# Integer roundings in the feed-forward, late key stores between head loads, and block maxima in halves, in a two-layer decoder kernel

## The chip, the cores and the metric

One core of a Trainium2 chip runs the whole program in one launch. TensorE (PE), VectorE (DVE), ScalarE (ACT), GpSimd (POOL) and SyncE (SP, which here only issues transfers) each follow their own instruction list and wait for one another on semaphores. The metric is the device time of one execution in microseconds; a median of three executions stands for a kernel.

## The reference

Two decoder layers with a layer norm after each of six blocks, on x (2 x 512 x 256) with a context of 2 x 1024 x 256. Layer 0: self-attention across the heads, cross attention with rotary embedding, and a feed-forward whose activations and weights are rounded. Layer 1: causal self-attention with spectrally normalised weights, cross attention, and a mixture of eight experts with capacity. The part that the change touches most:

```python
def act_qdq(x):                      # 16 bit
    scale = max(max(|x|) / 32767, 1e-12)
    return clip(round(x / scale), -32768, 32767) * scale
x = act_qdq(x)
up = act_qdq(x @ lpbq_dequant(w_up).T)        # lpbq: 4 bit, blocks of 32
gate = act_qdq(x @ lpbq_dequant(w_gate).T)
sig = clip(round(sigmoid(gate) * 65536), 0, 65535) / 65536
gate = act_qdq(gate * sig)
o = act_qdq(gate * up)
return o @ lpbq_dequant(w_down).T
# layer 1, for W_qkv (256 x 768) and W_proj (256 x 256):
v = W @ u;  v = v / |v|;  u2 = W.T @ v;  u2 = u2 / |u2|
W_used = sigma_param / (v . W u2) * W
```

## The kernel before, in words

The program is written out per engine; the order of an engine's work is the order of its code, and semaphores (`sg(...)`) tie the engines together. Four attention passes run through one scheme, `attend`: two cross-attention passes (`passes[0]`, `passes[1]`, one for each batch, `full`), and later two causal ones. A cross pass has 16 heads in 8 pairs; each head has four row tiles of 128 x 1024 scores. For a tile PE makes the scores, DVE adds the mask and takes the row extreme (L1487), ACT takes the exponent (L1143), PE turns the result (L775), ACT and DVE copy it (L1028, L1497), PE multiplies with the values, and once per head PE turns the head's result back (L797). The pairs 1 to 6 of a cross pass are a hardware loop on each engine (`over_pairs`).

SP loads a head's query and key parts (`head`, L387) when the scores of the head two before it are done. While the first pass runs, POOL prepares the second pass's query and key parts (`late_rope`, `late_split`, L1846) and its mask (`late_mask`, L332), and `store_late` (L447, L452) writes these parts to memory, from where the second pass's heads are loaded. The second pass begins with `normalise_heads` of the first; behind it, at the end of pair 0, DVE takes the maxima of the weights' blocks of 32 (`block_scales` for w_up and w_gate), from which POOL dequantises beside the pass (`beside_second`).

The feed-forward works on six chunks f of 128 x 1024: PE multiplies (`gate_up`, gates first, then ups, two halves each), ACT copies out (`gu_out`), DVE takes each chunk's maximum (`amax`), and a scale is made across the partitions (`scale_of`: DVE reduces, PE spreads through a matmul with ones, `amax_spread`, DVE finishes). Rounding is adding and subtracting a large float, `MAGIC`. The gate is scaled on ACT (L1203), taken back to a whole number on POOL (L1910), put through the sigmoid on ACT (L1227), rounded and clamped on POOL (L1916, L1917) and multiplied on DVE (L1613); the second product is at L1628, with the up part rounded on POOL (L1926, L1927). `hidden_rounded` rounds the result on DVE for the down projection. The spectral norms (`sn_product`, `spectral`, `sn_norms`) lie between these steps on DVE and PE, and POOL scales the weights at the end (L1929, L1930).

## Time and profile before

| | us |
|---|---|
| median of 3 executions | 968.32 (966.98 to 968.80) |
| the profiled execution | 965.59 |
| its span, first to last instruction | 963.8 |
| PE busy | 761.4 (79%) |
| DVE busy | 698.9 (73%) |
| ACT busy | 463.2 (48%) |
| POOL busy | 268.7 (28%) |

The profiled execution is 2.73 us below the median; 1.79 us of its time lie outside the span. The shares are means over stages with different limits: the two cross passes lie from about 200 to 486 us, the feed-forward from 510 to 640, the causal passes from 668 to 792.

### The profile page before, as it was taken

The numbers are of one execution on the slowest core, as the hardware profiler recorded it, in microseconds if no ns is written. First come the engines' busy times: TensorE is split into PE (matmuls) and PEld (weight loads), VectorE is DVE, ScalarE is ACT, GpSimd is POOL, SyncE is SP. The second block draws the span as 40 slices with busy tenths as digits, with TensorE's granted clock in tenths as the row PEclk, the third lists the DMA queues.
The fourth block names the chain that finished last, engine by engine and source line by source line (L and its number), as shares of the span: only waits on it lengthen the run. The fifth ranks groups of instructions, "written<-read, shape, count | busy, mean of one in ns | idle before, by whom it ended". The sixth has DMA issues, their size and how long they took to land.

```text
span 963.8 us, 13756 instructions
## 1 busy us (share of the span) xinstructions
PE 761.4 (79%) x4334; PEld 485.5 (50%) x4334; DVE 698.9 (73%) x1378; ACT 463.2 (48%) x797; POOL 268.7 (28%) x245
## 2 busy tenths in 40 slices
PE   5687787689999888999987961497999988999370
PEld 2556555345555555555553431364555545677160
DVE  4999997678888798888848478855888864234225
ACT  0111121268888776888832363026888862222320
POOL 0633623714554700530004185310000000000304
PEclk9899998799999999999997985699999999999775
DMA  8110110621011640111020002447211100000323
GB/s 306 56 44 1 44 34 28 225 80 36 29 34 37 231 137 25 37 37 37 13 88 0 1 0 87 137 144 247 89 58 53 56 9 1 1 1 1 118 90 98
DMA packets 52405, 66.25 MB, mean 69 GB/s; under 512 B 4036, under 2 KB 44196, under 8 KB 51844
## 3 DMA queue, kind: packets, MB, share of 16 engines
q1 hardware_dynamic: 51584, 63.54, 20.1%
q0 software_dynamic: 768, 2.10, 0.7%
q8 instruction: 26, 0.43, 0.2%
q14 instruction: 23, 0.19, 0.1%
q10 hardware_dynamic: 4, 0.00, 0.0%
HBM read 42.56 MB, written 19.92 MB: 65 GB/s over the span
## 4 chain that ended last, share of the span: by engine, by line
PE 53%; DVE 25%; ACT 10%; issue 6%; DMA 2%; POOL 2%; SPq 2%; ACTq 0%; DVEq 0%; POOLq 0%
PE psum L567 36%; PE psum L775 14%; DVE R L244 4%; ACT R L1143 4%; DVE R L1376 4%; DVE R L252 3%; ACT R L1028 3%; DVE small L1564 2%; PE psum L797 2%; DVE R L1628 1%; DVE R L1613 1%; DVE X L1350 1%; DVE stats L1343 1%; SPq L452 1%; DVE X L1338 1%
## 5 line engine op out<-in xcount | busy, mean ns | idle before, releaser
L1143 ACT ACTIVATE R<-R,negm 128x1024 f32<-128x1024 f32 (+4 forms) x256 | 213.4, 852 | 29.9 <-DVE negm L1487 14.6
L775 PE MATMUL psum<-ident_s,R 128*128 128x128 f32 x1344 | 192.6, 276 | 29.5 <-ACT R L1028 14.7
L1028 ACT ACTIVATE R<-psum 128x512 f32<-128x512 f32 (+3 forms) x275 | 140.6, 516 | 124.3 <-PE psum L567 92.9
L775 PEld LDWEIGHTS psum<-ident_s,R 128*128 128x128 f32 x1344 | 156.7, 142 | 76.5 <-ACT R L1143 46.6
L1497 DVE COPY R<-psum 128x512 f32<-128x512 f32 (+1 forms) x192 | 122.9, 640 | 3.6 <-PE psum L775 3.4
L567 PE MATMUL psum<-qks 96*128 96x512 bf16 (+3 forms) x384 | 116.2, 359 | 6.7 <-DMA qks<-k_parts 3.3
L1885 POOL COPY vst<-R 128x128 f32<-128x128 f32 (+2 forms) x64 | 18.1, 285 | 304.3 <-PE psum L567 242.1
L567 PE MATMUL psum<-R,vst 128*32 128x512 f32 x768 | 102.1, 604 | 0.0
L1487 DVE CUSTOM_DVE_ANT_0 R<-psum,R 128x1024 f32<-128x1024 f32 x64 | 77.9, 1220 | 19.1 <-issue 11.5
L567 PE MATMUL psum<-R 128*128 128x128 f32 (+2 forms) x448 | 82.8, 340 | 1.0 <-ACT R L1028 0.9
L567 PEld LDWEIGHTS psum<-qks 96*128 96x128 bf16 x384 | 32.6, 98 | 85.3 <-DVE negm L1487 51.7
L1484 DVE CUSTOM_DVE_ANT_0 R<-psum,causal_s 128x128 f32<-128x128 f32 (+3 forms) x128 | 59.6, 485 | 18.0 <-issue 15.5
L567 PEld LDWEIGHTS psum<-R 128*128 128x128 f32 x448 | 61.8, 195 | 18.0 <-issue 13.2
L567 PE MATMUL psum<-R,ident_s 128*128 128x256 f32 x256 | 58.7, 389 | 14.6 <-DVEq L1339 8.2
L1788 POOL TENSOR_TENSOR rstd<-small 128x4 f32<-128x4 f32 x12 | 16.3, 1355 | 174.4 <-DVE small L1357 174.3
L567 PEld LDWEIGHTS psum<-R,ident_s 128*128 128x128 f32 x256 | 49.3, 195 | 23.9 <-DVE R L252 10.4
L1028 ACT ACTIVATE work<-psum 128x512 f32<-128x512 f32 x64 | 38.3, 598 | 34.6 <-PE psum L567 33.6
L1095 ACT ACTIVATE R<-R 128x256 f32<-128x256 f32 x8 | 3.3, 416 | 100.3 <-DVE R L1381 100.3
L1487 DVE CUSTOM_DVE_ANT_0 R<-psum,xT_s 128x1024 f32<-128x1024 f32 x32 | 39.1, 1221 | 10.2 <-issue 7.5
L567 PE MATMUL psum<-wqkv,xT_s 128*128 128x384 f32 (+1 forms) x96 | 36.5, 515 | 11.4 <-DMA R<-in_L_bout 9.0
L1487 DVE CUSTOM_DVE_ANT_0 R<-psum,cs 128x1024 f32<-128x1024 f32 x32 | 39.0, 1220 | 8.7 <-issue 8.7
L1666 DVE TENSOR_REDUCE small<-psum 128x1 f32<-128x1024 f32 x8 | 9.8, 1225 | 45.2 <-PE psum L567 45.2
(271 smaller groups left out, 1214.9 us busy)
## 6 DMA issues: line engine op xcount, KB each, us to landing
qks<-q_parts SPq DMA_DIRECT2D x64, 96.0 KB
qks<-k_parts SPq DMA_DIRECT2D x32, 192.0 KB
R<-in_ctxT SPq DMA_DIRECT2D x2, 2048.0 KB, 7.7
R<-in_W SPq DMA_DIRECT2D x2, 2048.0 KB, 11.1
qks<-k_parts SPq DMA_DIRECT2D x32, 96.0 KB
q_parts<-R SPq DMA_DIRECT2D x7, 384.0 KB, 2.6
R<-in_attn_mask SPq DMA_DIRECT2D x1, 2048.0 KB, 9.0
R<-in_ctx SPq DMA_DIRECT2D x1, 2048.0 KB, 8.3
```

What stands on the lines that cost most here:

```text
L244: return eng.tensor_tensor(prodA.rearrange("p (h g d) -> p h g d", h=H, g=H)[:, h0:h1], q[:, h0:h1].unsqueeze(2).broadcast_to([P, n, H, HD ...
L252: return eng.tensor_tensor(prodB.rearrange("p (g h d) -> p g h d", g=H, h=H)[:, :, h0:h1], esc.rearrange("p (h g) -> p g h", h=H)[:, :, h0 ...
L567: return pe.matmul(o, l, r, start=a, stop=z, skip_group_check=True)
L775: m = pe.transpose(ps[bank][:, k * P:k * P + P], prob_of(p, j)[:, (k0 + k) * P:(k0 + k) * P + P], ident[:])
L797: m = pe.transpose(ps[7][:, q * P:q * P + P], otT[:, q * P:q * P + P], ident[:])
L1028: return act.activation(o, i, ACT.Copy)
L1143: act.activation(prob_of(p, j)[:, 0:w], tneg[j % 4][:, 0:w], ACT.Exp, bias=negm[:, j % 4:j % 4 + 1], scale=-1.0).then_inc(sg("exped"), 1)
L1376: link(dve.tensor_reduce(ssc, prodA.rearrange("p (n d) -> p n d", d=HD), AX, ALU.add))
L1484: m = dve.tensor_tensor_reduce(tneg[j % 4][:, 0:w], ps[b0][:, 0:w], mk, 1.0, HUGE, ALU.add, ALU.min, negm[:, j % 4:j % 4 + 1])
L1487: m = dve.tensor_tensor_reduce(tneg[j % 4], score_pair[j % 2], mk, 1.0, HUGE, ALU.add, ALU.min, negm[:, j % 4:j % 4 + 1])
L1497: dve.tensor_copy(pT[j // 4][:, k0:k0 + nk, (j % 4) * P:(j % 4) * P + P], ps[bank][:, 0:nk * P].rearrange("p (k q) -> p k q", k=nk))\
L1564: return dve.tensor_reduce(scl(c), src, AX, ALU.max, apply_absolute_value=True)
```

## The change

The two factors of the feed-forward's products become 16-bit integers, written by the engines as they scale: the gate by ACT (`g16`, no POOL step after it), the clamped sigmoid by POOL (`s16`), the rounded gate product by ACT (`gs16`), the up part by POOL in one operation in place of two (`u16`). DVE multiplies the integers to float with a product of two tensors. The rounding for the down projection is split: ACT scales and adds `MAGIC` chunk by chunk, DVE subtracts.

The spectral norms move: POOL makes the products with u, ACT sums their rows, PE multiplies the weights with the vectors behind all gate and up matmuls, a matmul with ones sums over the partitions, ACT takes the sums, and POOL makes powers and factors on all 128 partitions. Two one-column activations load ACT's sigmoid and exponent tables ahead of their use. The down weights are turned ahead of the fourth scale, and the first half of the up part's scale stands ahead of the last gate product.

In the first cross pass each `store_late` follows a pair of head loads; in the second, DVE's loop is written out and the block maxima are taken in halves in pairs 1 to 3.

```diff
+g16 = [(R1[:, 6144 + 512 * f:6656 + 512 * f] if f < 4 else R3[:, 1024 + 512 * f:1536 + 512 * f]).bitcast(I16)
+       for f in range(FC)]
+s16 = [ffn_g[:, f, 512:1024].bitcast(U16) for f in range(FC)]
+gs16 = [ffn_g[:, f, 0:512].bitcast(I16) for f in range(FC)]
+u16 = [R3[:, 512 * f:512 * f + 512].bitcast(I16) for f in range(FC)]
...
-def over_pairs(eng, body, p):
-
-    if not p["full"]:
+def over_pairs(eng, body, p, unrolled=False):
+
+    if not p["full"] or unrolled:
...
-    for n in range(6):
-        sp.wait_ge(sg("part_last"), 6 + n + 1)
-        store_late(n)
+        if i >= 2:
+            sp.wait_ge(sg("part_last"), 6 + i - 2 + 1)
+            store_late(i - 2)
...
-    sp.wait_ge(sg("scaled"), 4)
+    sp.wait_ge(sg("gs_rounded"), FC)
...
+        pe.wait_ge(sg("sn_v"), 2 * w + 2)
+        for a in range(0, n, P):
             for c in range(KC):
-                m = mm(ps[4 + a // 384][0:1, 0:e - a], vv[:, c:c + 1], wt[:, c, a:e], c == 0, c == KC - 1)
+                m = mm(ps[7][:, at + a // P:at + a // P + 1], wt[:, c, a:a + P],
+                       small[:, 8 + 2 * w + c:9 + 2 * w + c], c == 0, c == KC - 1)
...
-        if n == 6:
-            pe.wait_ge(loaded["l1"], 80)
-            spectral(0)
-        if n == 2 * FC - 1:
-            spectral(1)
...
+    spectral(0)
+    spectral(1)
+    amax_spread(2)
+    weights_transposed(6, ((2, KC, FC),))
+    amax_spread(3)
...
+    pe.wait_ge(sg("sn_squared"), 1)
+    mm(ps[7][:, 16:28], ones[:], small[:, 28:40], True, True).then_inc(sg("sn_summed"), 1)
...
+    load(small[:, 24:25], t["L1_sigma_qkv"].unsqueeze(0).broadcast_to([P, 1]), "ffn")
+    load(small[:, 25:26], t["L1_sigma_proj"].unsqueeze(0).broadcast_to([P, 1]), "ffn")
...
+    def gate_int(f):
+        act.activation(g16[f], ffn_g[:, f, :], ACT.Copy, scale=scl(INV + 2)).then_inc(sg("g_int"), 1)
+
+    def row_sum(n, src, dst):
+        act.activation(src, src, ACT.Copy, accum_out=small[:, dst:dst + 1]).then_inc(sg(n), 1)
+
+    act.wait_ge(sg("consts_on_chip"), 1)
+    act.activation(small[:, 473:474], ones[:, 0:1], ACT.Sigmoid)
     for n in range(2 * FC):
         gu_out(n)
+    for k in range(4):
+        act.wait_ge(sg("sn_product"), k + 1)
+        row_sum("sn_v", R3w[:, 768 * k:768 * k + 768] if k < 2 else R3w[:, 1024 + 256 * k:1280 + 256 * k], 8 + k)
+    for n in range(3):
         gu_out(2 * FC + n)
     act.wait_ge(sg("scaled"), 2)
+    gate_int(0)
+    gu_out(2 * FC + 3)
     for f in range(FC):
+        act.wait_ge(sg("g_int"), f + 1)
+        act.activation(ffn_s[:, f, :], g16[f], ACT.Sigmoid, scale=scl(SCL + 2)).then_inc(sg("sigmoid"), 1)
+        if f < 4:
             gu_out(2 * FC + 4 + 2 * f)
+        if f + 1 < FC:
+            gate_int(f + 1)
+        if f < 4:
             gu_out(2 * FC + 5 + 2 * f)
+    act.wait_ge(sg("sn_ready"), 2)
+    copy(small[:, 12:20], ps[7][:, 0:8]).then_inc(sg("sn_copied"), 1)
+    wT_out(6, (2,))
+    act.wait_ge(sg("scaled"), 4)
+    for f in range(FC):
+        act.activation(gs16[f], ffn_s[:, f, :], ACT.Copy, scale=scl(INV + 3)).then_inc(sg("gs_rounded"), 1)
     for m_ in range(KC):
         act.wait_ge(sg("xproj_ready"), m_ + 1)
         copy(xwqk[:, m_, :], ps[4 + m_][:, 0:D]).then_inc(sg("xproj_copied"), 1)
+    act.activation(small[:, 474:475], ones[:, 0:1], ACT.Exp)
+    act.wait_ge(sg("sn_summed"), 1)
+    for k, (a, e) in enumerate(((16, 18), (18, 20), (20, 26), (26, 28))):
+        act.activation(small[:, 480 + a:480 + e], ps[7][:, a:e], ACT.Copy, accum_out=small[:, 12 + k:13 + k])\
+            .then_inc(sg("sn_norms"), 1)
+    act.wait_ge(sg("scaled"), 5)
+    for i in range(NT):
+        o = ffn_u[:, :, i * P:i * P + P]
+        scaled(o, o, 4).then_inc(sg("h_rounded"), 1)
...
+    def block_max(w, g0, g1):
+
+        wn = wnat(w).rearrange("p r n -> p (r n)").rearrange("p (g n) -> p g n", n=QB)
+        link(dve.tensor_reduce(bsc[:, w, 0, g0:g1], wn[:, g0:g1, :], AX, ALU.max, apply_absolute_value=True))
...
-                if j == 7 and first and p is passes[1]:
-                    dve.wait_ge(loaded["ffn"], 16 * 4)
-                    block_scales(0)
-                    block_scales(1)
-        over_pairs(dve, body, p)
+                if p is passes[1] and 1 <= i <= 3 and j in (3, 7):
+                    step = 2 * (i - 1) + j // 4
+                    if step == 0:
+                        dve.wait_ge(loaded["ffn"], 16 * 4)
+                    if step % 3 < 2:
+                        block_max(step // 3, 24 * (step % 3), 24 * (step % 3) + 24)
+                    else:
+                        block_scales(step // 3)
+        over_pairs(dve, body, p, p is passes[1])
...
+    block_max(2, 0, 48)
     block_scales(2)
-    sn_product(0)
-    sn_product(1)
...
+    def up_amax(f):
         dve.wait_ge(sg("gu_copied"), 2 * FC + 2 * f + 2)
         link(amax(AMXU + f, ffn_u[:, f, :]))
+
+    def gated(f):
+        dve.wait_ge(sg("s_int"), f + 1)
+        link(TT(ffn_s[:, f, :], g16[f], s16[f], ALU.mult))
+        link(amax(AMX + f, ffn_s[:, f, :]))
+
+    for f in range(FC - 1):
+        up_amax(f)
+        gated(f)
+    up_amax(FC - 1)
+    scale_begin(AMXU, FC)
+    gated(FC - 1)
+    scale_end(1, scl(SCL))
...
-        link(dve.scalar_tensor_tensor(ffn_u[:, f, :], ffn_g[:, f, :], MAGIC, ffn_u[:, f, :],
-                                      ALU.subtract, ALU.mult))
+        link(TT(ffn_u[:, f, :], gs16[f], u16[f], ALU.mult))
...
-        rounded(o, o, 4).then_inc(sg("hq_ready"), 1)
+        dve.wait_ge(sg("h_rounded"), i + 1)
+        TS(o, o, MAGIC, None, ALU.subtract).then_inc(sg("hq_ready"), 1)
...
-        if 4 <= h < 8:
-            dequantise((h - 4) // 2, h % 2)
+        if 6 <= h < 8 or 9 <= h < 11:
+            dequantise(0 if h < 8 else 1, h % 2 if h < 8 else (h - 9) % 2)
...
+    pool.wait_ge(loaded["l1"], 80)
+    at = 0
+    for w, c in ((0, 0), (0, 1), (1, 0), (1, 1)):
+        n = (3 * D, D)[w]
+        TT(R3w[:, at:at + n], (wqkv1, wproj1)[w][:, c, :], R3u[:, 768 * w:768 * w + n], ALU.mult)\
+            .then_inc(sg("sn_product"), 1)
+        at += n
+
     for f in range(FC):
         pool.wait_ge(sg("sigmoid"), f + 1)
+        link(TS(ffn_s[:, f, :], ffn_s[:, f, :], 65535.0 / 65536.0, 0.0, ALU.min, ALU.max))
+        TS(s16[f], ffn_s[:, f, :], 65536.0, 1.0, ALU.mult, ALU.mult).then_inc(sg("s_int"), 1)
+    pool.wait_ge(sg("sn_v"), 4)
     pool.wait_ge(sg("scaled"), 3)
     for f in range(FC):
+        TS(u16[f], ffn_u[:, f, :], small[:, INV + 1:INV + 2], 1.0, ALU.mult, ALU.mult).then_inc(sg("u_int"), 1)
+    pool.wait_ge(sg("sn_copied"), 1)
+    TT(small[:, 28:40], small[:, 8:20], small[:, 8:20], ALU.mult).then_inc(sg("sn_squared"), 1)
+    pool.wait_ge(sg("sn_norms"), 4)
+    link(TT(small[:, 16:18], small[:, 14:16], half[:, 0:2], ALU.pow))
+    link(TT(small[:, 18:20], small[:, 12:14], phalf[:, 0:2], ALU.pow))
+    link(TT(small[:, 16:18], small[:, 16:18], small[:, 18:20], ALU.mult))
+    pool.wait_ge(loaded["ffn"], 64)
+    link(TT(small[:, 26:28], small[:, 16:18], small[:, 24:26], ALU.mult))
```

SP's queue at the seam of the two cross passes, before: the last two head loads of the first pass, then the stores of query parts (from `downT` and `R`) and the first of the key parts (there are 22 rows of stores, up to the next head load).

```order
L387 DMA qks<-q_parts 96x1x512 [waits s_ready]
L387 DMA qks<-k_parts 96x1x1024
L387 DMA qks<-q_parts 96x1x512 [waits s_ready]
L387 DMA qks<-k_parts 96x1x1024
L447 DMA q_parts<-downT 128x3x512 [waits part_last]
L447 DMA q_parts<-downT 128x2x512
L447 DMA q_parts<-R 128x512
L447 DMA q_parts<-R 128x3x512 [waits part_last]
L447 DMA q_parts<-R 128x2x512
L447 DMA q_parts<-R 128x512
L452 DMA k_parts<-wqkv 128x2x512 [waits part_last]
```

After: the last two head loads of the first pass, the last four stores, and the first load of the second pass.

```order
L394 DMA qks<-q_parts 96x1x512 [waits s_ready]
L394 DMA qks<-k_parts 96x1x1024
L394 DMA qks<-q_parts 96x1x512 [waits s_ready]
L394 DMA qks<-k_parts 96x1x1024
L459 DMA k_parts<-wout 128x2x512 [waits part_last]
L459 DMA k_parts<-R 128x512
L459 DMA k_parts<-wout 128x2x512
L459 DMA k_parts<-wout 128x512
L394 DMA qks<-q_parts 96x1x512 [waits s_ready,part_stored1,batch_stored1]
```

The other stores stand between the head loads ahead of these.

DVE in the second cross pass, before: the end of pair 0, a row extreme (ISA), the two sets of block scales, and the loop's branch.

```order
L1487 ISA R,negm<-psum,xT_s 128x1024 [waits mask,s_ready,exped]
L1487 ISA negm 128x1
L1331 TENSOR_REDUCE small<-R 128x48 [waits ld_ffn]
L1332 TENSOR_SCALAR small<-small 128x48 [waits ch_v]
L1333 RECIPROCAL small<-small 128x48 [waits ch_v]
L1331 TENSOR_REDUCE small<-downT 128x48
L1332 TENSOR_SCALAR small<-small 128x48 [waits ch_v]
L1333 RECIPROCAL small<-small 128x48 [waits ch_v]
L277 UNCONDITIONAL_BRANCH
```

After: one of the six places, in pair 1 behind the row extreme of its last tile but two ahead; `osum` is the sum of a head's result.

```order
L1491 TENSOR_REDUCE osum<-psum 128x4x17 [waits o_ready]
L1483 COPY R<-psum 128x4x128 [waits tV]
L1473 ISA R,negm<-psum,xT_s 128x1024 [waits mask,s_ready,exped]
L1473 ISA negm 128x1
L1350 TENSOR_REDUCE small<-R 128x24
L1483 COPY R<-psum 128x4x128 [waits tV,ch_v]
L1473 ISA R,negm<-psum,cs 128x1024 [waits mask,s_ready,exped]
```

A reduction of 24 blocks stands where nothing stood, and the copy behind it waits for it (`ch_v`).

ACT around the gate's scale, before: 12 gate and 4 up copies, three scalings, a copy, and the first sigmoid with its table.

```order
L1028 ACTIVATE R<-psum 128x512 [waits gu_ready] x16
L1203 ACTIVATE R<-R,small 128x1024 [waits scaled]
L1203 ACTIVATE R<-R,small 128x1024 x2
L1028 ACTIVATE R<-psum 128x512 [waits gu_ready]
L1227 ACT_TABLE_LOAD
L1227 ACTIVATE R<-R,small 128x1024 [waits g_int]
L1028 ACTIVATE R<-psum 128x512 [waits gu_ready]
```

After: the table first, then the gate copies, four row sums, three up copies, and the first scaling and sigmoid with one copy between.

```order
L1218 ACT_TABLE_LOAD
L1218 ACTIVATE small<-ones 128x1 [waits consts_on_chip]
L1027 ACTIVATE R<-psum 128x512 [waits gu_ready] x12
L1215 ACTIVATE R,small<-R 128x768 [waits sn_product] x2
L1215 ACTIVATE R,small<-R 128x256 [waits sn_product] x2
L1027 ACTIVATE R<-psum 128x512 [waits gu_ready] x3
L1212 ACTIVATE R<-R,small 128x1024 [waits scaled]
L1027 ACTIVATE R<-psum 128x512 [waits gu_ready]
L1231 ACTIVATE R<-R,small 128x1024 [waits g_int]
L1027 ACTIVATE R<-psum 128x512 [waits gu_ready]
```

The sigmoid now follows ACT's own scaling (`g_int`), not POOL's step.

## Rows read from the trace of the kernel before

**Rows 1.** Windows: length, then busy us of PE, PEld, DVE, ACT, POOL; clock, DMA.

```profile
372.00:484.00 112.00, 105.27 (x789) 64.61 (x786) 97.95 (x212) 90.68 (x117) 23.69 (x23) 1.00 0.10 29
...
550.00:595.00 45.00, 23.38 (x62) 12.65 (x60) 31.73 (x41) 22.54 (x29) 28.40 (x24) 0.76 0.00 0
595.00:617.00 22.00, 0.84 (x3) 0.55 (x3) 20.07 (x23) 5.36 (x6) 14.43 (x10) 0.50 0.27 97
```

**Rows 2.** Timeline of PE, 335 to 370; start, us, operation, [idle before <-releaser].

```profile
336.35 0.61 PE L567 MATMUL psum<-qks 96*128 96x512 bf16 x2 [3.29 <-DMA qks<-k_parts]
...
344.47 0.60 PE L797 MATMUL psum<-ident_s,work 128*128 128x128 f32 x4
...
353.02 0.60 PE L797 MATMUL psum<-ident_s,work 128*128 128x128 f32 x4
...
358.28 0.66 PE L775 MATMUL psum<-ident_s,R 128*128 128x128 f32 x4 [1.38 <-DVE R L1497]
...
364.66 0.66 PE L775 MATMUL psum<-ident_s,R 128*128 128x128 f32 x4 [3.75 <-DVE R L1497]
...
367.40 1.06 PE L797 MATMUL psum<-ident_s,work 128*128 128x128 f32 x4
```

**Rows 3.** Timeline of SP's queue at the end of the first pass.

```profile
315.53 0.99 SPq L447 DMA_DIRECT2D q_parts<-downT  x2
...
331.69 0.77 SPq L387 DMA_DIRECT2D qks<-q_parts  x1
```

**Rows 4.** Timeline of POOL in the first pass, the last late part and mask.

```profile
306.58 1.17 POOL L1846 TENSOR_TENSOR R<-att,wout 128x512 bf16<-128x512 f32 x1
...
330.23 2.38 POOL L332 TENSOR_TENSOR cs<-wq,cs 128x1024 f32<-128x1024 f32 x1
```

**Rows 5.** Timeline of DVE in the second pass.

```profile
359.28 1.75 DVE L1331 TENSOR_REDUCE small<-R 128x48 f32<-128x1536 f32 x1
```

**Rows 6.** Timeline of ACT, feed-forward and start of self-attention.

```profile
530.01 0.60 ACT L1028 ACTIVATE R<-psum 128x512 f32<-128x512 f32 x1 [1.12 <-PE psum L567]
...
555.84 1.28 ACT L1227 ACT_TABLE_LOAD   x1
557.13 1.15 ACT L1227 ACTIVATE R<-R,small 128x1024 f32<-128x1024 f32 x1
...
670.45 1.28 ACT L1143 ACT_TABLE_LOAD   x1 [1.01 <-DVE negm L1484]
```

**Rows 7.** Timeline of DVE in the feed-forward.

```profile
545.24 1.22 DVE L1564 TENSOR_REDUCE small<-R 128x1 f32<-128x1024 f32 x1 [3.21 <-ACT R L1028]
...
549.10 0.16 DVE L1581 TENSOR_TENSOR small<-small 128x1 f32<-128x1 f32 x1
...
560.64 1.97 DVE L1613 SCALAR_TENSOR_TENSOR R<-R 128x1024 f32<-128x1024 f32 x1 [9.82 <-POOL R L1917]
...
580.44 1.23 DVE L1613 SCALAR_TENSOR_TENSOR R<-R 128x1024 f32<-128x1024 f32 x1
...
585.47 1.22 DVE L1564 TENSOR_REDUCE small<-R 128x1 f32<-128x1024 f32 x1
...
595.31 1.92 DVE L1628 SCALAR_TENSOR_TENSOR R<-R 128x1024 f32<-128x1024 f32 x1 [0.28 <-ACT R L1203]
...
611.85 1.22 DVE L1564 TENSOR_REDUCE small<-R 128x1 f32<-128x1024 f32 x1
```

**Rows 8.** Timeline of POOL in the feed-forward.

```profile
553.35 2.07 POOL L1910 TENSOR_SCALAR R<-R 128x1024 f32<-128x1024 f32 x2 [21.58 <-ACT R L1203]
...
561.50 2.01 POOL L1916 TENSOR_SCALAR R<-R 128x1024 f32<-128x1024 f32 x1
...
605.70 2.51 POOL L1929 TENSOR_SCALAR wqkv<-wqkv,small 128x1536 f32<-128x1536 f32 x1
```

**Rows 9.** Timeline of PE in the feed-forward.

```profile
530.01 2.74 PE L567 MATMUL psum<-wqkv,small 128*1 128x384 f32 x8
...
616.95 23.20 PE L567 MATMUL psum<-downT,R 128*128 128x256 f32 x96 [2.52 <-DVE R L1587]
```

More of the change, by code:

```diff
@@ L15 @@
 U32 = mybir.dt.uint32
+I16 = mybir.dt.int16
+U16 = mybir.dt.uint16
 P = 128
@@ L719, in spectral @@
             def spectral(w):
-                n = (3 * D, D)[w]
+                n, at = ((3 * D, 0), (D, 6))[w]
                 wt = (wqkv1, wproj1)[w]
-                pe.wait_ge(sg("sn_v"), w + 1)
-                wait(pe, sg("sn_rows"), w)
-                vv = small[:, 8 + 2 * w:10 + 2 * w]
-                for c in range(KC):
-                    mm(ps[7][0:1, 0:1], vv[:, c:c + 1], vv[:, c:c + 1], c == 0, c == KC - 1)
-                for a in range(0, n, 384):
-                    e = min(n, a + 384)
+                pe.wait_ge(sg("sn_v"), 2 * w + 2)
+                for a in range(0, n, P):
                     for c in range(KC):
-                        m = mm(ps[4 + a // 384][0:1, 0:e - a], vv[:, c:c + 1], wt[:, c, a:e], c == 0, c == KC - 1)
+                        m = mm(ps[7][:, at + a // P:at + a // P + 1], wt[:, c, a:a + P],
+                               small[:, 8 + 2 * w + c:9 + 2 * w + c], c == 0, c == KC - 1)
                 m.then_inc(sg("sn_ready"), 1)
@@ L865, in _ @@
                 gate_up(n)
-            pe.wait_ge(sg("sn_scale"), 1)
-            mm(ps[7][:, 4:6], ones[0:1, :], small[0:1, 20:22], True, True).then_inc(sg("sn_spread"), 1)
+            spectral(0)
[3 more added lines that the diff above has]
+            amax_spread(3)
             pe.wait_ge(loaded["xw"], 48)
@@ L1032, in _ @@
             act.wait_ge(loaded["stage_a"], 64)
-            load(small[0:1, 24:25], t["L1_sigma_qkv"].unsqueeze(0), "ffn")
-            load(small[0:1, 25:26], t["L1_sigma_proj"].unsqueeze(0), "ffn")
+            load(small[:, 24:25], t["L1_sigma_qkv"].unsqueeze(0).broadcast_to([P, 1]), "ffn")
+            load(small[:, 25:26], t["L1_sigma_proj"].unsqueeze(0).broadcast_to([P, 1]), "ffn")
             def k0_part0(n):
@@ L1232, in _ @@
                 copy(xwqk[:, m_, :], ps[4 + m_][:, 0:D]).then_inc(sg("xproj_copied"), 1)
-            wT_out(6, (2,))
-            act.wait_ge(sg("scaled"), 4)
-            for f in range(FC):
-                scaled(ffn_g[:, f, :], ffn_g[:, f, :], 3).then_inc(sg("gs_rounded"), 1)
+            act.activation(small[:, 474:475], ones[:, 0:1], ACT.Exp)
[7 more added lines that the diff above has]
+                scaled(o, o, 4).then_inc(sg("h_rounded"), 1)
             xT_out(2, 0, QT)
@@ L1566, in _, with scale_begin @@
             spread = [0]
-            def scale_of(n, col0, k, unit):
+            def scale_begin(col0, k):
                 link(dve.tensor_reduce(scl(AMX + 7), small[:, col0:col0 + k], AX, ALU.max))
@@ L1573, in scale_of, with scale_end @@
                 spread[0] += 1
+            def scale_end(n, unit):
                 dve.wait_ge(sg("amax_spread"), spread[0])
@@ L1582, in scale_of @@
                 dve.nop().then_inc(sg("scaled"), 1)
+            def scale_of(n, col0, k, unit):
+                scale_begin(col0, k)
+                scale_end(n, unit)
             def rounded(dst, src, n):
```

74 lines of the change are left out of this document (removed).

## The prediction

> **What bounds the kernel now.** I read the busy time by stretches first. In the second cross-attention pass PE is busy 105.27 of 112 us and DVE 97.95 [rows 1]: PE sets the pace there, and DVE has 14.05 us to spare, 1.07 us in each head of 8.55 us. In the feed-forward it is the other way round: from 550 to 595 PE works 23.38 of 45 us and from 595 to 617 only 0.84 of 22, where DVE has 20.07. So in the passes a cut counts only where PE stands still, and in the feed-forward the serial path through ACT, POOL and DVE counts.
>
> Then I read PE's timeline around the seam of the two passes, with L797 (once per head) as the clock. From 344.47 to 353.02 a head takes 8.55 us; PE has waited 3.29 us for a head load at 336.35; from 353.02 to 367.40 a head takes 14.38, with PE idle 1.38 and 3.75 us for DVE [rows 2]. SP's queue, POOL and DVE say why [rows 3 to 5]. Last, ACT, DVE, POOL and PE in the feed-forward [rows 6 to 9].
>
> **Stores of late key parts.** Before, SP issues all 22 stores from 315.53 on, and the first head load of the next pass goes out at 331.69 [rows 3]; PE gets it at 336.35, 4.66 us later. After, three or four stores follow each pair of head loads: at 0.5 us each (0.99 for two) 2 us in a gap of 8.55. Only the last four are left at 315.53; they are out by 317.5, and the head load waits for scores one head after its predecessor's, so near 322.6, and is there 4.66 later, at 327.3. PE wants it at 336.35 - 3.29 = 333.06. The stores' new place also makes head loads queue behind their wait for the late parts; the last part is ready at 306.58 + 1.17 = 307.75 [rows 4], before SP comes to it, so there is no new wait. The next late thing is the mask: POOL ends it at 330.23 + 2.38 = 332.61, and DVE needs it after the first scores, past 333.06: a margin of some 1 us. Term: **3.3 us** (bounds 2 to 3.3).
>
> **Spread block maxima.** The head that holds them costs 14.38 - 8.55 = 5.83 us. PE's 1.38 us of idle there comes ahead of the reduction at 359.28, behind DVE's normalisation of the first pass, and stays. The reduction of 1536 elements takes 1.75 [rows 5]; a half is about 0.95 (0.15 fixed, the rest halved). After, four halves and two pairs of small operations (0.65 each by the same stretch) stand in six different half pairs, against 1.07 us that DVE has free per head. I charge 0.5 for all. If nothing hides them they cost 4 x 0.95 + 2 x 0.65 = 5.1 and the term is -0.6; if all is hidden and the 1.38 shrinks too, 5.8. It is nearer to hidden, by DVE's share in [rows 1]. Term: 5.83 - 1.38 - 0.5 = **4.0 us**. The unrolled DVE loop only drops small instructions beside a PE-bound pass: nothing.
>
> **The feed-forward, by milestones.**
> (a) Last gate maximum. ACT's gate copies come every 0.60 + 1.12 = 1.72 us; after the sixth, at 530.01 [rows 6], PE goes to the spectral norm for 2.74 us [rows 9], later once more, and DVE's last gate maximum starts at 545.24, having waited 3.21 for ACT [rows 7]. After, both norm blocks stand behind all gate and up matmuls: six more copies, 530.01 + 6 x 1.72 = 540.33, done at 540.93, maximum at 541.05. Gained: 4.2.
> (b) First product. Before it starts at 560.64 after 9.82 us of waiting for POOL [rows 7]; ahead of it stand ACT's scalings, a table load of 1.28 and the first sigmoid at 557.13 [rows 6]. After, the scale is ready 4.0 us behind the maximum's start as before (545.24 to 549.26), at 545.1; the third up copy can begin at 540.33 + 3 x 1.72 + 0.4 (PE's spread matmul) = 545.9, and the four row sums on ACT (2.7 us, from 0.60 and 1.15 for 512 and 1024 elements) end ahead of it. Then copy 0.60, ACT's integer gate 1.15, copy 0.60, sigmoid 1.15, and small gaps: 549.4. The table load is done early, while ACT waits for PE. POOL's two operations at 1.05 each: 551.6. Product at 551.7; gained so far 8.9.
> (c) End of the gate loop. Per chunk DVE has a product of 1.23 alone (580.44) and two maxima of 1.22 [rows 7]: 3.75 with gaps, more than PE's two copies at 1.72 = 3.44. So DVE paces. Six products, eleven maxima, gaps of 0.03 and 0.5 for the first half of a scale: 21.8, and one meeting with POOL at 0.6: 551.7 + 22.4 = 574.1, where it was 585.47 + 1.22 = 586.69. Gained 12.6.
> (d) Between the loops. One scale takes 2.8 us (from 545.24 + 1.22 to 549.26); its first half now lies ahead of the last product: 1.4 more (bounds 0 and 2). Gained 14.0.
> (e) Second loop. It took 595.31 to 613.07, four products at 1.9 beside POOL and two at 1.23 [rows 7]. POOL now has six conversions instead of twelve operations, but its norm factors and weight scalings fall into the same stretch: A meeting costs 1.9 - 1.23 = 0.7; I take one and a half of the four away, 1.0 (bounds 0 and 2.8, none and all). Gained 15.0.
> (f) First rounded chunk. DVE's pair becomes ACT's scaling (768 elements, about 0.88) and DVE's half: 0.4 lost. Gained **14.6 us** at PE's down projection, which then takes its own 23.20 [rows 9] whatever DVE does.
>
> What no row shows is a 16-bit integer written by ACT or POOL. Below, it costs as float does (1.15, 1.05). Above, I take POOL's two-input operation with a bf16 result [rows 4], 1.17 for 512, so 2.34 for 1024. I take the lower end, since a POOL instruction of one tensor is the same work but for the type.
>
> **Exponent table.** At 670.45 the first exponent of the self-attention waits 1.28 us for its table [rows 6], on the chain. After, a dummy exponent loads it in ACT's idle time before the down projection. Term: **1.3 us**. The Trainium skill (ScalarE: Activation LUTs, What ACT_TABLE_LOAD costs) gives about 2.7 us for a switch, the load and a drain of 1.4. By it the sum would be 1.4 larger; but in [rows 6] the first sigmoid starts 1.29 after its load began, so the trace decides.
>
> **Costed at nothing.** The norm's factors end on POOL near 598: ACT's six scalings are done near 580.0 + 6 x 1.15 = 587, two copies, a table load and four small sums take some 4 us, and POOL's powers, products and weight scalings (2.51 for the larger, [rows 8]) some 7. The projections that need them follow the down projection, not before 616.95 - 14.6 + 23.2 = 625.5. Without that cover every us late counts. The loads of the two factors now write 128 partitions, but some 580 us ahead of their use.
>
> **Sum.** 3.3 + 4.0 + 14.6 + 1.3 = 23.2. The profiled execution took 965.59, which gives 942.4. The median of the runs is 968.32, 2.7 higher, so I say **945.0** for a median. A difference under 0.2% (1.9 us) can't be told here from none.
>
> **Rivals.**
> *The port.* DVE's products and POOL's instructions take turns: 1.23 alone, 1.92 at 595.31 with POOL busy, and POOL's 1.03 becomes 2.01 at 561.50 [rows 7, 8]. If longer integer writes or POOL's norm tail make all twelve products meet POOL, they cost 12 x 0.7 = 8.4 instead of the 2.3 that I left in (one meeting, and two and a half): 6.1 off the gain, 951.1. For it: POOL has work in both loops. Against: it has fewer instructions. The Trainium skill (SBUF — State Buffer, SBUF: two separate sides) says that these two share a port pair as an exclusive lock, the later one blocking for the whole instruction; the rows agree.
> *Maxima not hidden.* Nothing is saved in the pass but the seam: 4.6 off, 949.6. For it: PE waited for DVE at once at 358.28. Against: the spare 1.07 per head.
> *Integer writes are slow on POOL.* Slower than before, if one takes d us above 4.9: 549.4 + 6 x (1.05 + d) for the gate, then 6d for up, and 10.6 for what follows, against 616.95 + 8.6. At 6 us it would be 13 us slower, 981. Nothing in the rows speaks for it but that none shows such a write.
> *16-bit products run twice as fast.* 3.2 off the second loop and 1.9 off the first (there ACT paces at 3.44): 940. Against: the products still write float, and nothing here shows such a rate.
>
> **How the numbers follow.** Forecast 0.66, within 941 to 948; port 0.15; maxima 0.08; slow integers 0.04; fast products 0.07. The range 937 to 955 leaves out the slow integers and a few tails. All cases but one are faster by more than 0.2%: 0.95; same 0.01, slower 0.04.
>
> **What would show it.** Right: no wait for a head load at the seam and L797 at 8.55 us across it; DVE's gate products from 9 us earlier, at 1.23 mostly; the first down-projection matmul some 22 us earlier in the span; no table load at the first self-attention exponent. Wrong: POOL's conversions far above 1.1 us; DVE's halves followed by PE idle; POOL's weight scaling ending behind the down projection; a mask or store that holds the second pass's first row maximum.

## The result, and the profile after

The changed kernel takes 938.79 us (median of 4 runs, 937.66 to 941.99), the kernel before, timed beside it, 968.56 (4 runs, 966.98 to 970.63): a ratio of 0.9697, 95% interval 0.9666 to 0.9728. Two later repeats gave 0.9713 and 0.9702. So the change gains 28 to 30 us. The forecast was 945.0, with 937 to 955 as range: held, but 6.2 us too slow, and the sum of 23.2 us is what has to be looked at.

The profiled execution of the changed kernel took 939.63 us. Against the profiled 965.59 of before that is 26.0 us shorter. The same PE instruction, looked up in both traces, says where it arose:

| PE instruction | before | after | shift | gained since the row above |
|---|---|---|---|---|
| last transposes ahead of the seam | 331.56 | 332.95 | +1.39 | -1.39 |
| first L797 behind the seam (L800 in the changed file) | 344.47 | 342.40 | -2.07 | 3.46 |
| first gate matmul | 516.42 | 509.88 | -6.54 | 4.47 |
| first down-projection matmul | 616.95 | 594.11 | -22.84 | 16.30 |
| L797 of the second head of the third pass | 679.01 | 654.33 | -24.68 | 1.84 |
| end of the span | 963.8 | 937.8 | -26.0 | 1.3 |

PE's timeline across the seam, changed kernel (answers to [rows 2]):

```profile
333.86 0.60 PE L800 MATMUL psum<-ident_s,work 128*128 128x128 f32 x4
...
342.40 0.60 PE L800 MATMUL psum<-ident_s,work 128*128 128x128 f32 x4
...
350.95 0.60 PE L800 MATMUL psum<-ident_s,work 128*128 128x128 f32 x4
...
356.21 0.66 PE L778 MATMUL psum<-ident_s,R 128*128 128x128 f32 x4 [1.38 <-DVE R L1483]
...
361.17 0.60 PE L800 MATMUL psum<-ident_s,work 128*128 128x128 f32 x4
```

The head that crosses the seam takes 8.54 us and has no wait for a DMA. The head of 14.38 us in [rows 2] now takes 10.22: the 1.38 us behind DVE's normalisation have stayed, the 3.75 us are gone. SP's queue shows the stores out of the way (compare [rows 3]; the last store is out 5 us ahead of the head load):

```profile
317.93 0.99 SPq L459 DMA_DIRECT2D k_parts<-wout  x2
324.01 0.76 SPq L394 DMA_DIRECT2D qks<-q_parts  x1
```

One of the four halves on DVE (answers to [rows 5]):

```profile
365.89 0.95 DVE L1350 TENSOR_REDUCE small<-R 128x24 f32<-128x768 f32 x1
```

and what PE waits behind that half:

```profile
367.62 0.66 PE L778 MATMUL psum<-ident_s,R 128*128 128x128 f32 x4 [0.16 <-DVE R L1483]
```

The feed-forward on DVE: the last gate maximum, products and last maximum of the first loop, products and last maximum of the second (answers to [rows 7]):

```profile
533.32 1.22 DVE L1554 TENSOR_REDUCE small<-R 128x1 f32<-128x1024 f32 x1 [2.21 <-ACT R L1027]
...
543.70 1.23 DVE L1609 TENSOR_TENSOR R<-R 128x1024 f32<-128x1024 int16 x1 [4.81 <-POOL R L1915]
...
558.77 1.67 DVE L1609 TENSOR_TENSOR R<-R 128x1024 f32<-128x1024 int16 x1
...
564.64 1.22 DVE L1554 TENSOR_REDUCE small<-R 128x1 f32<-128x1024 f32 x1
...
572.97 1.87 DVE L1624 TENSOR_TENSOR R<-R 128x1024 f32<-128x1024 int16 x1 [0.29 <-ACT R L1243]
...
583.67 2.52 DVE L1624 TENSOR_TENSOR R<-R 128x1024 f32<-128x1024 int16 x1
...
588.74 1.22 DVE L1554 TENSOR_REDUCE small<-R 128x1 f32<-128x1024 f32 x1
```

On ACT both table loads now lie in idle time, the first far ahead of the first sigmoid, and a 16-bit write takes 1.14 us (answers to [rows 6]):

```profile
505.46 1.28 ACT L1218 ACT_TABLE_LOAD   x1
...
538.48 1.14 ACT L1212 ACTIVATE R<-R,small 128x1024 int16<-128x1024 f32 x1
540.20 1.14 ACT L1231 ACTIVATE R<-R,small 128x1024 f32<-128x1024 int16 x1
...
578.58 1.28 ACT L1247 ACT_TABLE_LOAD   x1
```

POOL's pair for a sigmoid, and its larger weight scaling, beside the product of 2.52 us (answers to [rows 8]):

```profile
541.43 1.04 POOL L1914 TENSOR_SCALAR R<-R 128x1024 f32<-128x1024 f32 x1 [12.57 <-ACT R L1231]
542.55 1.05 POOL L1915 TENSOR_SCALAR R<-R 128x1024 uint16<-128x1024 f32 x1
...
583.58 1.54 POOL L1928 TENSOR_SCALAR wqkv<-wqkv,small 128x1536 f32<-128x1536 f32 x1
```

PE's norm matmuls stand behind all gate and up products, and the down projection comes 22.84 us sooner (answers to [rows 9]):

```profile
553.24 2.73 PE L574 MATMUL psum<-small,wqkv 128*128 128x1 f32 x24
...
594.11 23.36 PE L574 MATMUL psum<-downT,R 128*128 128x256 f32 x96 [2.78 <-DVE R L1631]
```

### The profile page after: what moved, and what is told of

It is laid out like the page before. It is cut to its first block, busy times and chain, and to the rows that moved or that the text cites. A ratio compares the mean times of both kernels' runs of the same rounds, so it can differ in the third digit from the quotient of the medians.

```text
span 937.8 us, 13659 instructions
## 1 busy us (share of the span) xinstructions
PE 755.1 (81%) x4346; PEld 484.5 (52%) x4346; DVE 681.3 (73%) x1303; ACT 473.6 (50%) x824; POOL 261.4 (28%) x241
## 4 chain that ended last, share of the span: by engine, by line
PE 53%; DVE 25%; ACT 10%; issue 7%; POOL 2%; DMA 1%; ACTq 0%; SPq 0%; POOLq 0%; DVEq 0%
PE psum L574 36%; PE psum L778 14%; ACT R L1142 5%; DVE R L246 4%; DVE R L1398 4%; DVE R L254 4%; ACT R L1027 3%; DVE small L1554 2%; PE psum L800 2%; DVE R L1624 1%; DVE R L1609 1%; POOL R L1955 1%; DVE X L1372 1%; DVE stats L1365 1%; DVE X L1360 1%
## 5 line engine op out<-in xcount | busy, mean ns | idle before, releaser
L778 PEld LDWEIGHTS psum<-ident_s,R 128*128 128x128 f32 x1344 | 154.8, 141 | 72.8 <-ACT R L1142 45.8
L1473 DVE CUSTOM_DVE_ANT_0 R<-psum,R 128x1024 f32<-128x1024 f32 x64 | 77.9, 1220 | 19.9 <-issue 11.6
L1784 POOL TENSOR_TENSOR rstd<-small 128x4 f32<-128x4 f32 x12 | 16.3, 1354 | 176.1 <-DVE small L1379 176.1
L574 PE MATMUL psum<-wqkv,xT_s 128*128 128x384 f32 (+1 forms) x96 | 35.5, 503 | 11.5 <-DMA R<-in_L_bout 9.1
```

Source lines behind the costliest of these rows:

```text
L574: return pe.matmul(o, l, r, start=a, stop=z, skip_group_check=True)
L778: m = pe.transpose(ps[bank][:, k * P:k * P + P], prob_of(p, j)[:, (k0 + k) * P:(k0 + k) * P + P], ident[:])
L1473: m = dve.tensor_tensor_reduce(tneg[j % 4], score_pair[j % 2], mk, 1.0, HUGE, ALU.add, ALU.min, negm[:, j % 4:j % 4 + 1])
```

## The experiments

**Theory after the result.** The four terms are the mechanisms that the prediction named, they add up; what came on top is (1) TensorE's clock, which rises earlier or later under the same work, and (2) a profiled execution of before that was quicker ahead of the seam, and at the seam itself, than the other traces. **Rivals:** the parts help each other; the loop written out, not the halves, made the block maxima cheap; 16-bit operands are quick by themselves. Each kernel below was timed beside the kernel before on its own chip. Microseconds given behind a ratio are worked out from the ratio, and can differ from the difference of the two medians.

### Stores alone

```diff
             for i in range(1, H // 2):
                 head(sp, passes[0], q0_parts, k0_parts, i, 0)
                 head(sp, passes[0], q0_parts, k0_parts, i, 1)
-            for n in range(6):
-                sp.wait_ge(sg("part_last"), 6 + n + 1)
-                store_late(n)
+                if i >= 2:
+                    sp.wait_ge(sg("part_last"), 6 + i - 2 + 1)
+                    store_late(i - 2)
```

> The kernel before with one edit: each late key part is stored right after the head loads of its pair, instead of all six after the last pair. Theory: the head load of the second pass was late because six stores and their receipts stood ahead of it; it now comes before it is needed, the PE idle time of 3.29 us ahead of the first score matmul of that pass goes, and the whole is 3.3 to 3.5 us shorter (ratio about 0.9965). Rival: the stores, now between head loads, make head loads of the first pass late, and PE waits there instead; then the gain is under 2 us and new waits for qks stand in the first pass.

963.02 us against 968.91: ratio 0.9948, 0.9925 to 0.9972, that is 5.0 us (2.7 to 7.3). In its trace PE doesn't wait for a head load, in the first pass or at the seam, and against before's profile it gains the same 3.46 us across the seam as the changed kernel. So the rival falls.

### Block maxima alone, and the written-out loop alone

The first has the diff's block_max, its places in DVE's loop over pairs and POOL's later dequantisation; both have this line:

```diff
-                over_pairs(dve, body, p)
+                over_pairs(dve, body, p, p is passes[1])
```

> The kernel before with one edit: the block maxima of w_up and w_gate are taken in four halves over pairs 1 to 3 of the second pass, in an unrolled loop on DVE, and POOL's dequantisation follows them later. Theory: the 3.75 us wait of PE at the end of pair 0 goes, each half (0.95 us) costs PE under 0.2 us, and PE also no longer runs its next matmuls at the lower clock: 4.0 to 4.9 us shorter (ratio about 0.9955). Rival: half of each maximum shows on PE as well; then the gain is 2 us or less.

> The kernel before with only the loop of DVE over the pairs of the second pass written out, the block maxima left whole at the end of pair 0. Theory: the loop's branches cost DVE nothing that PE waits for: within 1 us of before (ratio 0.999 to 1.001), and the 3.75 us wait stays. Rival: the written-out loop is where the gain of the block maxima comes from; then it is about 4 us shorter.

The maxima: ratio 0.9946, 0.9922 to 0.997, so 5.2 us (2.9 to 7.6). The loop alone: 1.0005, 0.9981 to 1.0029, nothing. The halves do it, not the loop. The loop's trace showed something else. PE's wait at the seam with the old order of stores:

```profile
340.14 0.61 PE L567 MATMUL psum<-qks 96*128 96x512 bf16 x2 [4.44 <-DMA qks<-k_parts]
```

It is 4.44 us here, 4.48 with the maxima alone and 4.00 in the next kernel: before's profiled 3.29 [rows 2] is the shortest of four. And the wait is not the whole price. Here are windows over the head that crosses the seam (length, busy us of PE, PEld, DVE, ACT and POOL, granted clock, DMA), first before:

```profile
332.46:344.47 12.01, 8.23 (x62) 4.92 (x61) 7.59 (x14) 7.10 (x11) 0.73 (x3) 1.00 0.79 248
```

then the loop alone, and the changed kernel:

```profile
335.10:349.88 14.78, 9.86 (x62) 5.65 (x61) 7.69 (x14) 7.11 (x11) 0.73 (x3) 0.88 0.70 218
```

```profile
333.86:342.40 8.54, 8.05 (x62) 4.97 (x61) 7.59 (x14) 7.01 (x10) 0.71 (x3) 1.00 0.85 271
```

In before's profile the clock stays at 1.00 through the head. In the three other traces with the old order it falls behind the wait (0.88 over the head in each), the same matmuls keep PE busy for 9.8 to 9.9 us instead of 8.2, and the head takes 14.29 to 14.82 us. Against these the new order gains 5.7 to 6.3 us, and not 3.46.

### Feed-forward and exponent table alone

The changed kernel with the two edits above undone.

```diff
-                        if p is passes[1] and 1 <= i <= 3 and j in (3, 7):
...
+                        if j == 7 and first and p is passes[1]:
+                            dve.wait_ge(loaded["ffn"], 16 * 4)
+                            block_max(0, 0, 48)
+                            block_scales(0)
+                            block_max(1, 0, 48)
+                            block_scales(1)
```

> The changed kernel with the late key parts' stores and the block maxima put back to where they were before, so that the feed-forward and the exponent table alone are changed. Theory: the parts add up, so it gains what is left of the change: 16.3 us up to the first down-projection matmul, 1.3 to 1.7 us by the absent table load, 18 us in all (ratio 0.981 to 0.982). Rival: the feed-forward gained more than its share because the earlier parts changed what it meets (TensorE's clock at its first gate matmuls, transfers); then it gains 15 us or less, and the first gate matmuls run at the lower clock for the 6 us that they did before.

954.52 us: ratio 0.9845, 0.9806 to 0.9884, so 15.0 us (11.2 to 18.8). From the first gate matmul (519.85) to the first of the down projection (605.28) it takes 85.43 us, where before takes 100.53 and the changed kernel 84.23: 15.1 and 16.3 gained. All of the 1.2 between the two arises ahead of the last gate maximum, and PE's clock shows it. Windows of the first 6 us of gate matmuls: length, PE busy, granted clock, DMA. This kernel:

```profile
519.85:525.85 6.00, 6.00 (x7) 0.50 0.00 0
```

and the changed kernel:

```profile
509.88:515.88 6.00, 6.00 (x10) 0.69 0.00 0
```

At 0.50 (1.2 GHz) the same 6 us hold 7 matmuls, at 0.69 ten. PE's waits ahead of them are nearly the same (2.30, then 1.45 here and 1.66 there, and 2.40 us). So the rival was right, for 1.2 us: part of what the feed-forward gained is not its own. The other traces say what it goes with. By the granted clock of such windows the upper level comes 6.0 to 6.2 us after the first gate matmul in before, with the stores alone and here; 3.7 to 4.4 after it in all nine traces with the block maxima in halves and no matmuls added ahead of them, the maxima alone among them; and 2.8 with the loop alone, where nothing of the maxima is changed. So in these traces it goes with the edits to DVE's loop in the second pass, over 100 us earlier, and with the halves it shortens the first gate matmuls by 0.8 to 1.2 us. Whether an edit sets it, or the moment at which this work happens to come, no run settles.

### Seam and maxima together

> The kernel before with two edits, the interleaved stores and the spread block maxima, and the old feed-forward. Theory: the two add up: 4.2 us at the seam (the waits for a head load seen there so far are 3.3 to 4.5 us) and 4.5 us by the maxima, 8.7 us shorter than before (ratio 0.991). Rival: they bring more together than apart, and 11 us or more of the change's 28 us lie here (ratio 0.9885 or less).

Its edits are those of the first two kernels. 955.67 us against 968.01: ratio 0.9881, 0.9842 to 0.992, so 11.5 us (7.7 to 15.3). By the ratio alone this is where the rival was to begin. Apart they gave 5.0 and 5.2, and the intervals overlap widely. The trace shows no help of one for the other: against before's profile 3.46 us across the seam and 4.49 up to the gate products, as in the changed kernel, and 0.8 in the old feed-forward, the clock's part. With the seam as the three other traces of the old order have it, 5.7 to 6.3, the three make 11.0 to 11.6: the measured 11.5 needs no help. The terms apart make 5.0 + 5.2 + 15.0 = 25.2 us, or 11.5 + 15.0 = 26.5, against 28 to 30 together; each sum is uncertain by over 4. So a small gain of the whole above its parts is not excluded by the times, but the terms as the traces have them need none: 5.7 to 6.3 us at the seam, 4.5 by the maxima, 16.2 in the feed-forward and 1.8 by the exponent table, with the 1.3 at the end, make 29.5 to 30.1.

### The changed kernel repeated

> The changed kernel itself, unaltered, beside the runs of before on the same chip as the next three. Theory: the parts add up as measured apart (5.0, 5.2 and 15.0 us), so it is about 25 us faster than before (ratio 0.974), and the 29.8 us measured first were in part the scatter of its few runs. Rival: together the parts bring more than apart; then it is again 29 to 30 us faster (ratio 0.969 to 0.970).

> The changed kernel unaltered once more, on the chip of the three others, to compare them with. Theory: 25 to 28 us faster than before (ratio 0.971 to 0.974). Rival: 29.8 us as measured first (0.969).

938.23 us (ratio 0.9713, 0.9678 to 0.9748) and 938.98 (0.9702, 0.9662 to 0.9741): nearer to the first result than to the 25 us of the parts. In the traces the terms repeat: seam 3.46 in both, maxima 4.48 and 4.49, feed-forward 16.21 and 15.97. What moves is ahead of the seam: the last heads of the first pass start 1.69 us earlier than in before's profile in one, 0.79 later in the other, and over all 13 traces between 1.7 earlier and 4.1 later, 1.8 later on average, though nothing is changed there but two small loads. All of it arises ahead of the first pass's first L797: from there to the L797 ahead of the seam each of the 14 traces takes 111.11 us.

### Without the two table loads in idle time

```diff
-            act.activation(small[:, 473:474], ones[:, 0:1], ACT.Sigmoid)
...
-            act.activation(small[:, 474:475], ones[:, 0:1], ACT.Exp)
```

> The changed kernel without its two one-element activations that fetch the tables of Sigmoid and Exp in ACT's idle time. Theory: each table load (1.28 us in the trace) returns ahead of the first activation that needs it, on the path both times: 2.6 us slower than the changed kernel (ratio to it 1.0027). Rival: ahead of the first sigmoid ACT or DVE has slack, so that only the one ahead of the exponents costs: 1.3 us slower.

943.07 us against 938.23 for the changed kernel timed beside it: 4.8 slower by medians, more than either theory, though six runs of each spread over 6.7 and 7.8 us, so that the first theory's 2.6 is not excluded. Ahead of the exponents ACT's timeline shows the load on the path:

```profile
650.45 1.28 ACT L1142 ACT_TABLE_LOAD   x1 [1.01 <-DVE negm L1468]
```

The window from 655 to 660 (granted clock 0.52):

```profile
655.00:660.00 5.00, 4.87 (x22) 2.16 (x22) 2.52 (x10) 2.83 (x7) 0.13 (x1) 0.52 0.59 205
```

While ACT loads, PE is idle for 1.99 us instead of 0.71, and then its granted clock falls to the lower level until about 660. In the changed kernel it stays at 1.00 here. From the down projection to the third pass's steady heads this kernel takes 3.7 us longer: 1.28 for the load, 2.3 from the first exponent on, where the clock is low. Before's load cost it less, 1.84 with the clock's part, so in these two traces the price of this load is 1.28 us and 0.7 or 2.3 more, as the clock falls for a shorter or a longer time. The Trainium skill (ScalarE: Activation LUTs, What ACT_TABLE_LOAD costs) has about 2.7 us for a switch, the load and a drain. ACT's row agrees with the load alone, 1.28, and the next activation starts 1.30 after it began; the rest here was PE's clock and not ACT. The sigmoid's load, 1.28 us ahead of the first sigmoid, went with a first product 1.8 us late, 0.3 of it because the clock had risen later under the gate matmuls. At the down projection 0.4 of that was left: the product that took 2.52 us beside POOL in the changed kernel met POOL for less and took 1.76.

### POOL's weight scalings later

```diff
+            pool.wait_ge(sg("hq_ready"), 1)
             link(TS(wqkv1[:], wqkv1[:], small[:, 26:27], 1.0, ALU.mult, ALU.mult))
```

> The changed kernel with POOL's two weight scalings (1.54 and 1.64 us) held back until DVE has rounded the first hidden tile, so that they lie beside the down projection and not beside DVE's second loop of products. Theory: the 16-bit product that took 2.52 us where it met them takes 1.23, and the whole is 1.3 us shorter than the changed kernel (ratio to it 0.9986). Rival: the scalings now meet DVE's next hidden tiles (0.56 us each) and PE waits for those instead: no gain, or up to 1 us slower.

937.93 us against 938.23: a difference that these runs can't tell from none. In its trace the product that took 2.52 us:

```profile
580.80 1.23 DVE L1624 TENSOR_TENSOR R<-R 128x1024 f32<-128x1024 int16 x1
```

and the first gate to the first down-projection matmul takes 83.06 us, 1.2 less than the changed kernel. The scaling at 590.06 does stand beside DVE's next tiles, but PE doesn't wait for them. Of the 1.2 us 0.8 are lost again behind the fourth pass, where 765 to 770 have a granted clock of 0.50 in this trace and 0.67 in the changed kernel's first repeat. The Trainium skill (SBUF — State Buffer, SBUF: two separate sides) says that DVE and POOL lock each other out of a shared port pair; 1.23 without POOL's work beside it and 2.52 with it agree.

### Operands of 32 bits

```diff
-                link(TT(ffn_s[:, f, :], g16[f], s16[f], ALU.mult))
+                link(TT(ffn_s[:, f, :], ffn_g[:, f, :], ffn_s[:, f, :], ALU.mult))
```

and likewise the writes of ACT and POOL and the second product.

> The changed kernel with the four operands of the gate and up products written as 32-bit floats in place of 16-bit integers, so that they are not rounded (this leaves the rounding out). Theory: the gain lies in the passes that the writing engines save, not in the width of what they write: each product still takes 1.23 us, ACT's and POOL's writes 1.15 and 1.05 us, and the time is that of the changed kernel within 1 us. Rival: 16-bit operands are what makes the products and the writes cheap; then the products take longer than 1.23 us and the whole is 3 us or more slower.

941.08 us against 938.98 for the changed kernel timed beside it; the ratios to before are 0.9727 (0.9689 to 0.9766) and 0.9702 (0.9662 to 0.9741), so no difference is shown. Its first product:

```profile
544.50 1.23 DVE L1609 TENSOR_TENSOR R<-R 128x1024 f32<-128x1024 f32 x1 [4.80 <-POOL R L1915]
```

ACT's and POOL's writes take 1.14 and 1.05 us as with 16 bits, and first gate matmul to down projection takes 84.3, the changed kernel's 84.2. So the width of the operands is not where the gain comes from. What an integer write saves is the separate passes that round; what that alone is worth was not run, it is argued from the milestones (a) to (f) below.

### PE kept busy ahead of the down projection

```diff
+            kept_warm(50)
             amax_spread(4)
+            kept_warm(8)
             for i in range(NT):
                 pe.wait_ge(sg("hq_ready"), i + 1)
...
+            def kept_warm(n):
+                for _ in range(n):
+                    mm(ps[3][:, 0:D], ident[:], downT[:, 0, :], True, True)
```

> The changed kernel with matmuls added whose result nobody reads: 50 of 128x128x256 on PE while DVE runs the second loop of products, and 8 between the spread of the last scale and the down projection. In the changed kernel PE is idle there for 15 us, and the first 5 us of the down projection have a granted clock near 0.6. Theory: with PE busy the granted clock is 1.00 when the down projection begins, and its 23.36 us become about 21: 2.3 us shorter than the changed kernel (ratio to it 0.9975). Rival: the added matmuls end after the last maximum of the loop and delay the spread, or the clock falls again within the 2.8 us of the scale: no gain.

947.91 us, 9.7 slower than the changed kernel by medians. I had counted a call as one matmul; it is two, as the timeline of PE says:

```profile
576.53 23.47 PE L574 MATMUL psum<-downT,ident_s 128*128 128x256 f32 x100
599.84 0.38 PE L574 MATMUL psum<-work,ones 128*128 128x128 f32 x2
...
603.52 20.88 PE L574 MATMUL psum<-downT,R 128*128 128x256 f32 x96
```

The added work kept the spread back, and DVE waited 8.49 us for it where it had waited 0.89: that is the loss. The down projection itself took 20.88 us instead of 23.36, with a granted clock of 1.00 over its first 5 us instead of 0.52: the theory's 2.3 us were there.

### Both, sized anew, and ahead of the gate products

The scalings later, 25 and 6 calls instead of 50 and 8, and 16 calls ahead of the gate products:

```diff
-            ln_transposes(1)
+            ln_transposes(1, 0, QT)
+            kept_warm(5, upT[:, 0, 0:D])
+            ln_transposes(1, QT, NT)
+            kept_warm(5, upT[:, 0, 0:D])
...
             amax_spread(0)
+            kept_warm(6, upT[:, 0, 0:D])
```

> The changed kernel with three edits: POOL's weight scalings held back as before; 25 added matmul calls (50 of 128x128x256 in the trace) in the second loop of products and 6 ahead of the down projection, half of what overran before; and 16 added calls in PE's waits of 500 to 510 us ahead of the gate products. Nobody reads what the added calls write. Theory: 1.2 us by the scalings, 1.75 us at the down projection (what it saved before once its late start is taken off) and 1.7 to 2 us at the gate products, whose first four pitches are 0.85 us and become 0.43: 4.7 us shorter than the changed kernel in the same call (ratio to it 0.995). Rival: the added calls end late and PE's real work waits for them, or the clock falls in the waits left: less than 2 us, or slower.

935.00 us, ratio to before 0.9666, 0.9621 to 0.9711: it beats before, by 32 us. Against the changed kernel timed beside it (938.98) it is 4.0 shorter by medians, but its six times lie from 931.5 to 940.07, those of the changed kernel from 935.35 to 940.89, so that it beats this one is likely and not shown. In the trace both places do what was expected. The first 6 us of gate matmuls:

```profile
511.76:517.76 6.00, 6.00 (x15) 1.00 0.00 0
```

From the last L800 of the second pass (483.96) to the third pass's projections (616.69) it takes 132.7 us, 4.9 less than the first trace of the changed kernel and 5.4 less than the trace of the one timed beside it; 4.7 were forecast. Then it loses 3.2 again against that first trace in this one execution, the slowest of its six. Of these 1.7 go at the start of the third pass, where PE's clock falls (windows, 0.50 is the clock) and that of the changed kernel did not; the others come behind the fourth pass:

```profile
645.00:650.00 5.00, 4.36 (x18) 3.04 (x19) 4.11 (x15) 4.23 (x10) 0.03 (x1) 0.50 0.96 330
```

## Why the prediction was right, and where its sizes were off

The mechanisms held, and the forecast time was 6.2 us too long: 2.8 of it in the sum (942.4 forecast for the profiled execution, 939.63 measured), 3.4 in the step from it to a median. The 2.8 are themselves a balance: the places from the seam on gained 4.2 us more than forecast, and the changed kernel's profiled execution came 1.4 us later to the seam.

**Stores of late key parts**, forecast 3.3: 3.46 against before's profile in each trace with the new order, since nothing is left to wait for. The agreement is luck in part. The term was sized from the one wait of 3.29 us in one execution, with an upper bound of 3.3; in the three other traces with the old order the wait is 4.00 to 4.48 us, the clock falls behind it, and the same step is worth 5.7 to 6.3. What a wait does to the clock behind it was not in the term. The head load goes out at 324.01, 1.4 later than worked out, which is the shift of the whole run by then (1.39). The mask was no wait.

**Spread block maxima**, forecast 4.0: 4.47. The 1.38 us stayed, as said. In the head itself 14.38 - 10.22 = 4.16 were saved. A half takes 0.95, as said, and all of them and the scales gave 0.3 back, where 0.5 was charged. Another 0.6 came in the 1.3 us behind L797 at 367.40 [rows 2]: there before's matmuls, behind the 3.75 us wait, still ran at the lower clock.

**Feed-forward**, forecast 14.6: 16.30. By its own milestones, each taken from the one before it:

| step | forecast | measured | from the starts |
|---|---|---|---|
| (a) last gate maximum | 4.2 | 5.4 | 516.42 to 545.24, now 509.88 to 533.32 |
| (b) first product | 4.7 | 5.0 | to 560.64, now to 543.70 |
| (c) end of the gate loop | 3.7 | 3.9 | to 586.69, now to 565.86 |
| (d) between the loops | 1.4 | 1.5 | to 595.31, now to 572.97 |
| (e) second loop | 1.0 | 0.8 | to 613.07, now to 589.96 |
| (f) first rounded chunk | -0.4 | -0.3 | to 616.95, now to 594.11 |

Only (a) is off by more than 0.3, and there the clock rose 2.3 us sooner after the first gate matmul than in before. With the clock as in before, in the kernel with the feed-forward alone, (a) is 4.2 (519.85 to 544.49, 24.64 instead of 28.82). The integer writes took the lower of my two bounds. Of the twelve products three met POOL (1.67, 1.87 and 2.52 us) and lost 2.4 us; 2.3 were left in for meetings. The steps are read from milestones only: no run takes the feed-forward's edits (the integer writes, the moved norms, the scale begun early) apart.

**Exponent table**, forecast 1.3: the first exponent comes exactly 1.28 us sooner (671.75 to 647.79 against a shift of 22.68 ahead of it). 0.7 more came up to the third pass's L797 with PE's clock, which fell for a while in before and not after.

**Costed at nothing**: right. POOL's weight scalings end at 586.76, before the down projection starts. Of the last 1.3 us of the result's table 1.15 arise at the projection behind the fourth pass, where nothing is changed, and they are PE's clock. The 12 us behind that pass's last L797 (windows), before:

```profile
789.45:801.45 12.00, 9.48 (x36) 7.45 (x37) 5.74 (x13) 2.30 (x6) 0.00 (x0) 0.72 0.00 0
```

and after:

```profile
764.76:776.76 12.00, 9.27 (x42) 7.50 (x43) 6.76 (x17) 2.58 (x7) 0.17 (x1) 0.86 0.00 0
```

From there to PE's next transposes of `work` it is 110.62 us before and 109.47 after. In all 14 traces the two go together: 109.5 to 109.6 us in the eight with 0.86 (the three of the changed kernel, and the maxima alone, among them), 110.2 to 110.6 in the six with 0.72 (two variants of the changed kernel, the later scalings and PE kept busy, among them). What sets when the clock falls was not tried.

**The median.** I carried over the 2.7 us between before's profiled execution and its median. That step failed: it took one execution's luck for a constant. Before's profile is 1.8 us quicker ahead of the seam than the average of the 13 others. Its head-load wait (3.29) is 0.7 to 1.2 shorter than in the other three with that order of stores, and with the clock its seam head is 2.3 to 2.8 us shorter. The changed kernel has no such wait, and its profile lay 0.8 above its median. With the sum as it was and no such step, the forecast had been 942.4.

**Rivals.** *The port* took the 2.4 us above and not 8.4. *Maxima not hidden* fell with the 0.16 us wait behind a half, *slow integer writes* with 1.05 us, *16-bit products* with 1.23 us at either width.

## What to carry to other kernels

Split a serial stage at its milestones and cost each from the start of one instruction to the start of the next: five of six came within 0.3 us, and the one that didn't pointed at its cause. Put receipts and stores between loads, not ahead of the load that a stage begins with, and a long reduction into pieces no longer than its engine's slack per step. Do not size a wait from one execution, nor carry that execution's distance to the median over to a changed kernel, when the thing changed is a wait that varies: look at it in several traces, and at the granted clock behind it.

## What was not expected of the hardware

- TensorE's granted clock rises 2.8, 3.7 to 4.4 or 6.0 to 6.2 us after the start of the same gate matmuls, by kernel; why is open. Matmuls that nobody reads kept it at 1.00 there and ahead of the down projection (20.88 us instead of 23.36).
- A wait of PE can cost more than its length: the table load's 1.28 us came to 3.7 where the clock fell behind it, and a head-load wait 0.7 to 1.2 us longer made the seam 2.3 to 2.8 us longer.
- ACT's and POOL's writes of 16-bit integers (1.14 and 1.05 us for 1024) and DVE's product of two of them (1.23) take as long as those of floats.
